# Splitting the weights and the value bias between the taps of two feature groups in a dynamic convolution

### What does this kernel compute?

```python
x = query.transpose(0, 2, 1)
dw = depthwise_conv(x, dw_w)                 # 9 taps, padding 4
dwg = dw.reshape(b, H, IPG, l)
pw = einsum('bhil,hoi->bhol', dwg, pw_w).reshape(b, d, l) + pw_b[None, :, None]
ca = (pw.transpose(0, 2, 1) * query).reshape(b, l, H, IPG)
kern = einsum('blhi,hki->blhk', ca, ak_w) + ak_b.reshape(H, K)
w = softmax(kern, axis=-1)
v = query @ pt_w.T + pt_b                    # the values
out = einsum('blkhd,blhk->blhd', windows_of_9(v), w)
h = layernorm(h + out)
```

### What does the change do?

VectorE computes `wl`, `pth`, `ptl` and the copy into `wh`, with the signal `w_ready`, after the taps of group a and before those of group b. Before, it did so ahead of building `xa`. The instructions themselves and those of the other engines stay as they are.

```diff
             dve.wait_ge(bias_in, 64)
-            dve.wait_ge(w_hi, 1)
-            ch.link(nc.vector.scalar_tensor_tensor(wl[:], wst[:], WS, wh[:], ALU.mult, ALU.subtract))
-
-            ch.link(nc.vector.tensor_scalar(pth[:], ptb[:], WS, None, ALU.mult))
-            nc.vector.scalar_tensor_tensor(ptl[:], ptb[:], WS, pth[:], ALU.mult, ALU.subtract)
-            nc.vector.tensor_copy(wh[DB:P, O_PT + D:], wl[DB:P, O_PT + D:]).then_inc(w_ready, 1)
...
             for x, c, n, g, done in ((xa, ca, NT, 0, conv_a), (xb, cb, HT, 1, conv_b)):
                 if g:
+                    dve.wait_ge(w_hi, 1)
+                    ch.link(nc.vector.scalar_tensor_tensor(wl[:], wst[:], WS, wh[:], ALU.mult, ALU.subtract))
+
+                    ch.link(nc.vector.tensor_scalar(pth[:], ptb[:], WS, None, ALU.mult))
+                    nc.vector.scalar_tensor_tensor(ptl[:], ptb[:], WS, pth[:], ALU.mult, ALU.subtract)
+                    nc.vector.tensor_copy(wh[DB:P, O_PT + D:], wl[DB:P, O_PT + D:]).then_inc(w_ready, 1)
                     dve.wait_ge(xb_done, 1)
                 ch.link(nc.vector.tensor_scalar(c[:], x[:, 0:n, :], wdw[:, g, 0:1], None, ALU.mult))
```

### Where does the old version spend its time?

One profiled execution on the slowest core, in us unless ns is written; L12 is line 12 of the kernel. 1 busy time (PEld: TensorE's weight loads), 2 busy tenths in 40 slices (PEclk: granted clock), 3 DMA queues, 4 the chain that ended last, 5 costly groups with the idle time before them and its releaser, 6 DMA issues. The chain is left out here.

```text
span 1326.7 us, 26018 instructions
## 1 busy us (share of the span) xinstructions
PE 907.6 (68%) x8625; PEld 648.4 (49%) x8626; DVE 822.6 (62%) x1411; ACT 556.2 (42%) x980; POOL 472.3 (36%) x405
## 2 busy tenths in 40 slices
PE   6975549348789999424778777877852006999990
PEld 6863235225556666322355455555641004777770
DVE  6967777667744454474388787889457742333335
ACT  2462200335523333144577676775204333444440
POOL 0133228437002222152565454654114381222221
PEclk9995559669989999856599898998785557999995
DMA  8406000226402222325000000000002452221114
GB/s 232 143 8 143 12 0 0 89 70 210 158 18 59 57 59 59 134 94 130 1 2 2 2 1 2 1 2 2 1 6 85 155 188 54 53 56 53 52 44 166
DMA packets 53381, 86.29 MB, mean 65 GB/s; under 512 B 18973, under 2 KB 44033, under 8 KB 50233
## 3 DMA queue, kind: packets, MB, share of 16 engines
q1 hardware_dynamic: 45440, 69.57, 17.7%
q0 software_dynamic: 7584, 15.62, 3.4%
q10 hardware_dynamic: 281, 0.04, 0.0%
HBM read 58.88 MB, written 25.92 MB: 64 GB/s over the span
## 5 line engine op out<-in xcount | busy, mean ns | idle before, releaser
L922 POOL DMA_INDIRECT sums<-f_ys,f_xb x86 | 82.5, 960 | 334.4 <-DVE f_ys L1090 334.4
L1080 DVE TENSOR_TENSOR f_gl<-f_pt,f_gh 128x512 f16<-128x512 f32 (+1 forms) x104 | 82.8, 796 | 118.1 <-ACT f_gh L972 118.1
L1140 PE MATMUL f_py<-f_w,f_gh 128*128 (+1 forms) x1004 | 118.9, 247 | 6.6 <-DVE h L1085 4.7
L1074 DVE SCALAR_TENSOR_TENSOR f_g<-f_ph,f_act 128x512 f32<-128x512 f32 x61 | 42.0, 689 | 97.6 <-ACT f_act L961 97.6
L916 POOL DMA_INDIRECT slots<-f_xr,f_pos x72 | 77.6, 1078 | 56.0 <-DVEq L1052 34.7
L539 ACT ACTIVATE h<-h,n_shift,n_rstd 128x192 f32<-128x192 f32 x30 | 14.8, 539 | 191.1 <-DVE n_shift L507 191.1
L1140 PEld LDWEIGHTS f_py<-f_w,f_gh 128*128 128x128 f16 x1004 | 88.2, 98 | 10.2 <-DVE f_gl L1080 4.9
L1511 POOL TENSOR_TENSOR at_qsl<-at_qs,at_qsh 128x864 f16<-128x864 f32 x32 | 58.4, 1825 | 89.5 <-ACT at_qsh L1400 79.4
L961 ACT ACTIVATE f_act<-f_ph 128x512 f32<-128x512 f32 x61 | 36.4, 597 | 122.0 <-PE f_ph L87 121.7
L1151 PE MATMUL f_pt<-ident,f_g 128*128 128x128 f32 x502 | 72.1, 273 | 12.3 <-DVE f_gl L1080 12.2
L972 ACT ACTIVATE f_gh<-f_pt 128x512 f16<-128x512 f32 (+1 forms) x104 | 71.2, 685 | 14.4 <-PE f_pt L1151 14.2
(11 more groups left out here) (363 smaller groups left out, 2900.9 us busy)
## 6 DMA issues: line engine op xcount, KB each, us to landing
f_wst<-in_f_w SPq DMA_DIRECT2D x9, 1408.0 KB, 6.8
f_wst<-in_f_w SPq DMA_DIRECT2D x8, 1344.0 KB, 7.9
pp_x<-in_x SPq DMA_DIRECT2D x18, 480.0 KB, 3.5
f_xb<-slots SPq DMA_DIRECT2D x86, 96.0 KB, 1.9
f_xr<-sums SPq DMA_DIRECT2D x6, 1152.0 KB, 7.5
slots<-fill SPq DMA_DIRECT2D x10, 679.0 KB, 11.3
pp_wl<-in_tok_w SPq DMA_DIRECT2D x5, 720.0 KB, 14.6
f_xb<-slots SPq DMA_DIRECT2D x86, 33.0 KB, 1.9
```

The costliest lines, as they stand in the source:

```text
L922: nc.gpsimd.indirect_dma_start(out=sums, out_offset=bass.IndirectOffsetOnAxis(ap=xb[u][:, ROW + DB - 1:ROW + DB].bitcast(I32), axis=0), in ...
L1080: TT(gl[:, u % 2], pt[:].rearrange("p (m q) -> p m q", m=nm), gh[:, u % 2], ALU.subtract).then_inc(gl_done, 1)
L1140: ins = nc.tensor.matmul(py[:, 0:D], a[:, v, k, :], w[:, e, o + k * D:o + (k + 1) * D], start=(j == 0 and k == 0), stop=(j == 2 and k == n ...
```

### What were the times without the change?

| | before |
|---|---|
| median of 3 runs | 1326.65 us (1325.64 to 1327.86) |
| profiled execution, its own time | 1328.6 us |
| span of the profile | 1326.7 us |
| TensorE busy | 907.6 us (68%) |
| VectorE busy | 822.6 us (62%) |
| ScalarE busy | 556.2 us (42%) |
| GpSimd busy | 472.3 us (36%) |
| mean granted TensorE clock | 0.832 of full speed |

### What was expected?

One chain sets the pace: VectorE's taps, then pointwise products, bias products, halves and kern matmuls. Late values delay the third pointwise group 13.9 us; less 1 us, about 12.9 us more gives 1339.5 us, range 1336.5 to 1342 us.

### What happened to the run time?

The edit cost 0.92% of the run time.

| | before | after |
|---|---|---|
| median | 1326.62 us (4 runs, 1325.64 to 1327.86) | 1339.02 us (4 runs, 1338.14 to 1339.25) |
| span of the profile | 1326.7 us | 1337.2 us |
| mean granted TensorE clock | 0.832 | 0.831 |

The ratio is 1.0092, with a 95% interval of 1.0074 to 1.0109: the change costs 12.4 us. The spans of the profile differ by only 10.5 us: the profiled execution of the kernel before took 1328.6 us, 2.0 us above its median, and that of the changed kernel took 1339.04 us, next to its median.

A forecast was written before the change was run, and what follows sets the result against it.

The forecast's parts named there:

- late start of TensorE's value matmuls: Values move from 114.39 us to about 140 us, end near 164 us; group b's taps, done near 152 us, cover half.
- TensorE's order: On TensorE the pointwise products stand behind the values, so the third pointwise group begins near 167.4 us, 13.9 us later.
- VectorE comes out even: Group a's taps start 1.5 to 3.5 us earlier, splits take about 1.5 us, group b's taps start at 138.5 to 140.3 us.
- The rival: Values at full clock take 12.1 us, end with group b's taps, about 1327 us; doubted, within 0.2% given 0.04.
- The term that was mis-sized: First two pointwise groups add 2.93 us in the open; kern matmuls move from 164.32 us to about 178 us.
- an earlier start of the taps and a clock that may rise sooner: Allowance of 1 us taken off the delay, for earlier taps on VectorE and a sooner clock rise after the values.

### Why was the prediction right, and which term was off?

The forecast was 1339.5 us, about 12.9 us more than before; measured were 1339.02 us, 12.4 us more.

**The main cause.** The 12.4 us come from the late start of TensorE's value matmuls, which stand ahead of the pointwise products. TensorE computes the values first in this stage and the pointwise products behind them, and it waits for VectorE's splits before the first value. With the splits between the taps of the two groups, the values started at 140.28 us instead of 114.39 us and ended near 164.3 us, while VectorE was done with all taps at 152.71 us. VectorE then idled 13.13 us, until the first pointwise product was there. With the splits left in their old place and only the signal to TensorE sent late, the kernel took 1339.84 us, beside 1327.49 us of the kernel before on that chip: the whole loss, without moving any work. With three of the seven matmuls of each value tile left out, the changed kernel took 1330.86 us, 9.0 us less than that one; with the same matmuls left out, the kernel before took 1327.27 us, as long as with them.

**TensorE's order.** The forecast took it that the pointwise products could not pass the values. They did not: their input was ready at 138.33 us and the first ran at 164.26 us. By the Trainium skill, "TensorE: Matmul & The Clock Gate", section "Step-by-step: what each phase is for", only weight loads are pulled ahead and the matmuls stay in program order; the trace agrees, with these 25.9 us.

**VectorE comes out even.** The forecast had the taps of group a start 1.5 to 3.5 us earlier, the splits take about 1.5 us between the groups, and group b start between 138.5 and 140.3 us (by its own terms the lower end is 138.3 us). Measured were 1.94 us (117.13 us against 119.07 us for the second tap), 1.9 us with the gaps, and 140.26 us. The splits looked dear in their old place, 2.66 + 3.27 + 0.86 + 0.65 = 7.4 us, and took 0.97 + 0.25 + 0.35 + 0.21 = 1.8 us in the new one, but those 5.7 us were, by the trace, time spent waiting beside GpSimd, and the instructions that took their place waited as well: the add into `xa` took 4.58 us instead of 2.56 us, the first edge copy 3.30 us instead of 0.30 us, and the second copy and the first tap 0.9 us more together. The splits done a second time between the taps, into buffers that nothing reads, gave 1329.14 us, 1.7 us above the kernel before, with an interval that just reaches no change.

**The clock of the values.** The rival, in which the values run at full clock after the long pause and cost nothing, did not come: the granted clock was 0.50 of full speed (1.2 GHz) from 140.5 to 164.3 us, and the values took 24 us as before.

**The term that was mis-sized.** The forecast put the kern matmuls at about 178 us, 13.9 us later than before, from half-clock prices for the first two pointwise groups (2.93 us) and the old length for the other seven, and took only 1 us off the whole for an earlier start of the taps and a clock that may rise sooner. They came at 175.81 us, 11.5 us later than before. From the first pointwise product to the first kern matmul it took 11.55 us; by the forecast's terms it would have been 2.93 us and then the 10.76 us from the third group on, 13.7 us in all.

The clock rose sooner. In the kernel before, the last seven groups began at 153.56 us, after 10.26 us of pause, and ran at half clock until at least 159.0 us. In the changed kernel all nine followed directly on the values: half clock from 164.3 to 166.5 us, a mean of 0.92 from 166.5 to 173.2 us. Behind that, GpSimd set the pace: the kern matmuls wait for its nine subtractions into `csl`. Before, several of these stood 1.28 us apart, each held up, through VectorE and ScalarE, by a product at half clock; in the changed kernel the last eight ran back to back, 0.89 us each, from 168.37 to 175.47 us.

That the forecast of 12.9 us lies only 0.5 us from the measured 12.4 us is in part luck. In the traces its sum was 1.4 us too high for this stage (12.9 against 11.5 us), and the measured difference exceeds those 11.5 us by 0.9 us, which lies inside the interval of the ratio (9.8 to 14.5 us).

### What carries over to other kernels?

Before moving an instruction on a busy engine, list who waits for its result, and what stands behind that waiter in its own order: the price of the move is the part of that queue which no other engine's work covers any more, and not the length of the moved instructions. Here 24 us of matmuls moved, the taps of group b covered about 12 us of them, and the move cost 12.4 us, against 1.8 us for the instructions themselves. Matmuls that hide wholly behind another engine are free only where they stand; once they are shifted past the end of that cover, what sticks out counts: 8.7 us fewer of them gave back 9.0 us. An instruction that looks slow in one place may only be waiting beside another engine, and what is put in its place can then inherit the wait, as the add and the edge copies did here.

### What did the runs show of the hardware?

**VectorE and GpSimd take turns.** The timeline of GpSimd in the changed kernel:

```profile
105.37 3.31 POOL L662 TENSOR_TENSOR dc_xb<-xx 64x1664 f32<-64x1664 f16 x1
108.76 5.52 POOL L663 TENSOR_TENSOR dc_xb<-xx 64x1664 f32<-64x1664 f16 x1
114.36 0.72 POOL L665 TENSOR_TENSOR dc_xb<-xx 64x256 f32<-64x256 f16 x1
115.15 0.72 POOL L666 TENSOR_TENSOR dc_xb<-xx 64x256 f32<-64x256 f16 x1
```

VectorE's add into `xa` (106.52 us, 4.58 us long) ended at 111.10 us, 2.42 us after GpSimd's first add had ended at 108.68 us; alone it takes 2.56 us. GpSimd's next add took 5.52 us and ended at 114.28 us, and VectorE's edge copy, issued at 111.13 us and 0.30 us long when alone, ended at 114.43 us. In the kernel before, where VectorE ran the shorter split of the weights there, that GpSimd add took 3.95 us. So each looks as if it had waited for the other's instruction in flight. The Trainium skill, "SBUF — State Buffer", section "Who interferes with whom", has the two engines share a pair of ports; a VectorE instruction with two inputs in SBUF contends there with a GpSimd instruction that reads SBUF, and one that has the pair holds it to its end. The adds of the two engines here agree with this, by the ends just given: the VectorE add took 4.58 us beside GpSimd and 2.56 us alone. The length of a wait followed the rest of GpSimd's instruction and not the size of VectorE's own: 1x192 elements took 3.27 us beside it, in the kernel before, and 0.25 us without.

**A row of matmuls listed as busy throughout ran at half clock for 24 us.** It did so in both kernels (0.50 from 114.4 to 138.6 us before, from 140.5 to 164.3 us after). The pointwise products directly behind it, with 384 columns in 32 bits, ran at half clock too at first, and had a mean clock of 0.92 from 2.2 us after their start. What sets the two apart was not tried.
